# Images written out, direction sums on GpSimd, whole-image loads and two banks for moments, in the stage between scan and attention

**Trace summary.** How to read it: one execution, slowest core, us unless ns; L and a number is a source line. 1 busy time by engine, 2 the same in 40 slices (tenths; PEclk the granted TensorE clock), 3 DMA queues, 4 the chain that set the end, 5 groups by cost and what they waited for, 6 DMA issues and landing times. The chain is left out here.

```text
span 8264.2 us, 140390 instructions
## 1 busy us (share of the span) xinstructions
PE 6999.0 (85%) x42304; PEld 2637.2 (32%) x42304; DVE 7067.2 (86%) x7056; ACT 5293.7 (64%) x7973; POOL 3674.9 (44%) x2645
## 2 busy tenths in 40 slices
PE   6768888888888888888755489999999999999777
PEld 2223333333333333333222223232222322232344
DVE  5559999999999999999845588989888888988788
ACT  3346666666666666666554278888888888888422
POOL 0029999999999999999700000000000000000266
PEclk9989999999999999999877699999999999999999
DMA  3336666666566656666645410101101010100122
GB/s 115 120 122 206 204 202 200 207 203 206 197 206 206 204 199 205 205 203 203 210 171 180 141 33 14 37 26 31 31 25 31 20 37 17 38 26 27 48 66 67
DMA packets 554087, 1010.08 MB, mean 122 GB/s; under 512 B 88298, under 2 KB 321130, under 8 KB 553482
## 3 DMA queue, kind: packets, MB, share of 16 engines
q1 hardware_dynamic: 553756, 1005.35, 37.0%
HBM read 847.82 MB, written 157.25 MB: 122 GB/s over the span
## 5 line engine op out<-in xcount | busy, mean ns | idle before, releaser
L1641 DVE TENSOR_REDUCE at_top<-at_ring 128x2 f32<-128x1024 f32 (+2 forms) x2384 | 2610.0, 1129 | 356.7 <-PE at_ring L1464 222.3
L1588 ACT ACTIVATE at_weights<-at_ring,d 128x1024 f32<-128x1024 f32 (+3 forms) x2304 | 2384.0, 1041 | 518.6 <-PE at_ring L1487 313.5
L923 DVE TENSOR_TENSOR_SCAN ss_h<-ss_ps_decay,ss_carry,ss_drive 128x1024 f32<-128x1024 f32 x1025 | 2408.7, 2350 | 94.8 <-POOL ss_drive L854 57.0
L854 POOL TENSOR_TENSOR ss_drive<-ss_b_sb,ss_dx 128x1024 f32<-128x1024 f32 x1027 | 2418.0, 2355 | 0.1
L769 ACT ACTIVATE ss_ps_decay<-ss_delta,d 128x512 f32 (+1 forms) x2053 | 1399.1, 682 | 1072.1 <-DVE ss_h L923 1072.1
L620 PE MATMUL ss_ps_y<-ss_hc,c 128*128 128x512 f32 x4104 | 1989.6, 599 | 104.9 <-POOL ss_hc L886 104.7
L1634 POOL TENSOR_TENSOR at_o_out<-at_o_sb,at_inverse 128x512 f32<-128x512 f32 x64 | 81.3, 1270 | 3564.1 <-DMA at_inverse<-shares 3564.1
L1535 PE MATMUL at_ps_o<-at_weights,at_v_sb 128*32 128x256 f32 (+2 forms) x16896 | 1372.5, 397 | 14.7 <-ACT at_weights L1588 13.9
L932 DVE TENSOR_TENSOR ss_hc<-ss_h,ss_ps_c 128x832 f32<-128x832 f32 x1025 | 1046.9, 1021 | 41.2
L1474 PE MATMUL at_ring<-at_k_sb,at_q_sb 48*128 48x512 f16 (+3 forms) x4768 | 906.2, 379 | 183.6 <-DVE at_top L1641 47.5
L620 PEld LDWEIGHTS ss_ps_y<-ss_hc,c 128*128 128x128 f32 x4104 | 759.2, 190 | 850.7 <-issue 382.3
(11 more groups left out here) (205 smaller groups left out, 6265.0 us busy)
## 6 DMA issues: line engine op xcount, KB each, us to landing
ss_b_sb<-b_rows SPq DMA_DIRECT2D x1031, 512.0 KB, 3.7
ss_c_sb<-b_rows SPq DMA_DIRECT2D x1028, 96.0 KB, 3.4
cb_y<-scan_out SPq DMA_DIRECT2D x20, 2048.0 KB, 10.5
ss_x_in<-scan_in SPq DMA_DIRECT2D x66, 512.0 KB, 4.7
scan_in<-cf_dir SPq DMA_DIRECT2D x16, 2048.0 KB, 11.6
scan_out<-ss_y_sb SPq DMA_DIRECT2D x64, 512.0 KB, 4.6
ex_att<-attended SPq DMA_DIRECT2D x68, 256.0 KB, 2.7
at_v_sb<-values SPq DMA_DIRECT2D x65, 256.0 KB, 2.9
```

The source lines that it names most:

```text
L854: nc.gpsimd.tensor_tensor(drive[:, n % RING, :], b_sb[:, n % RING, :], dx[:, ds(half(q), STEP)], ALU.mult).then_inc(driven, 1)
L923: nc.vector.tensor_tensor_scan(h[:, n % KEPT, :], decay_of(n), drive[:, n % RING, :], initial=carry[:, ds(((q % SCAN_CHUNKS + SCAN_CHUNKS ...
L1588: nc.scalar.activation(weights[:, x % 2, p, :, off:BANK], ring[place][:, :].rearrange("p (e q) -> p e q", q=BANK)[:, :, off:BANK], ACT.Exp ...
L1641: nc.vector.reduce_max(top[:, :, p, t, kk], ring[slot][:, :].rearrange("p (e q) -> p e q", q=BANK)[:, :, 0:width], AX.X).then_inc(maxed, 1)
```

**Timings so far.**

- time, median of 3 runs: 8262.51 us (8261.87 to 8270.17)
- profiled execution, own time / span: 8266.04 / 8264.2 us
- busy over the whole span: PE, DVE, ACT, POOL: 85%, 86%, 64%, 44%
- mean granted clock of TensorE: 0.961
- first load of `conv_back` issued: 4088.71 us
- first means of image 0, last sum of the stage done: 4128.63, 4647.49 us
- so one image, a quarter of the difference: 129.7 us
- first reduction of attention on Vector: 4675.32 us
- TensorE in one q/k/v chunk at the faster pace (turns 0.66, q 1.02, k 1.02, v 1.05): 3.75 us

**Reference program.**

```python
# y: the scan's four directions; z: gate, l: left branch, both from earlier
wh  = y[:, 1].reshape(B, D_INNER, W, H).transpose(0, 1, 3, 2).reshape(B, D_INNER, L)
iwh = y[:, 3, :, ::-1].reshape(B, D_INNER, W, H).transpose(0, 1, 3, 2).reshape(B, D_INNER, L)
yc = y[:, 0] + y[:, 2, :, ::-1] + wh + iwh
...
mu, var = yc.mean(-1, keepdims=True), yc.var(-1, keepdims=True)
yc = (yc - mu) / jnp.sqrt(var + 1e-05) * ln_g + ln_b
yc = yc * _silu(z)
xr = jnp.einsum('bhwe,de->bhwd', yc, out_proj_w)
...
xr = _silu(_bn(_conv1x1(xr, cv_w), cv_g, cv_b))
out = jnp.concatenate([l, xr], axis=-1)
out = _silu(_bn(_conv1x1(out, cv3_w), cv3_g, cv3_b))
...
t = _to_tokens(out + x)              # then attention on _ln_t(t):
q, k, v = jnp.split(_ln_t(t) @ w_attn, 3, axis=-1)
```

**Change tried.** The loop over the four images is unrolled on every engine. The sums of the directions move from Vector to GpSimd, for all images but the first, and wait for one pair of directions each. The loads of directions for the next image are issued after the products with the gate; loads that wrapped around are gone. Gate and left branch get buffers for a whole image and one load each. The means alternate between two banks of PSUM and so do the variances. One table of functions is named for the logarithms and the exponentials. The low parts of q and k are worked out one chunk later in Vector's order.

```diff
-        gate_in, both, o_ch = (sb(n, [P, 2, BANK]) for n in ("gate_in", "both", "o_ch"))
+        gate_in, both = (sb(n, [P, CHUNKS, BANK]) for n in ("gate_in", "both"))
+        o_ch = sb("o_ch", [P, 2, BANK])
...
+        ps_means, ps_vars = (ps_mean, ps_out), (ps_var, ps_tok)
...
+        y_loaded = (y02_loaded, y13_loaded)
+
+        def add_directions(engine, b, k):
+
+            if k < 2:
+                engine.wait_ge(y_loaded[k], (b + 1) * 32)
+                return engine.tensor_tensor(y[k][:, :], y[k][:, :], y[k + 2][:, ::-1], ALU.add).then_inc(added, 1)
+            engine.wait_ge(added, b * 3 + 2)
+            rows = y[0][:, :].rearrange("p (r s) -> p r s", s=SIDE)
+            return engine.tensor_tensor(rows, rows, y[1][:, :].rearrange("p (s r) -> p r s", r=SIDE), ALU.add).then_inc(added, 1)
...
+            def load_gate(b):
+                sp.dma_start(gate_in[:, :, :].rearrange("p g t -> p (g t)"), gate[b]).then_inc(gate_loaded, 16)
+
+            def load_left(b):
+                sp.dma_start(both[0:HALF, :, :].rearrange("p g t -> p (g t)"), left[b]).then_inc(left_loaded, 16)
+
-            for k in range(DIRS):
+            for k in (0, 2, 1, 3):
                 load_y(0, k)
+            load_gate(0)
+            load_left(0)
             load_x(0)
...
-            with sp.Fori(0, IMAGES) as b:
+            for b in range(IMAGES):
                 first = b * CHUNKS
-                for g in range(CHUNKS):
-                    sp.wait_ge(gated, first + max(g - 1, 0))
-                    sp.dma_start(gate_in[:, g % 2, :], gate[b, :, cols(g)]).then_inc(gate_loaded[g % 2], 16)
...
-                for g in range(CHUNKS):
-                    if g == 2:
-                        sp.wait_ge(gated, first + CHUNKS)
-                    sp.wait_ge(out_done, first + max(g - 1, 0))
-                    sp.dma_start(both[0:HALF, g % 2, :], left[b, :, cols(g)]).then_inc(left_loaded[g % 2], 16)
-                    if g in (3, 5, 7):
-                        load_y((b + 1) % IMAGES, (3, 0, 1)[g // 2 - 1])
-                sp.wait_ge(xr_done, first + CHUNKS)
-                load_y((b + 1) % IMAGES, 2)
-
+                if b + 1 < IMAGES:
+                    sp.wait_ge(gated, first + CHUNKS)
+                    for k in (1, 3, 0):
+                        load_y(b + 1, k)
+                    sp.wait_ge(xr_done, first + CHUNKS)
+                    load_y(b + 1, 2)
...
+                if b + 1 < IMAGES:
+                    load_gate(b + 1)
+                    sp.wait_ge(out_done, first + CHUNKS)
+                    load_left(b + 1)
                 sp.dma_start(tokens.rearrange("(b g) p t -> b p g t", g=CHUNKS)[b],
                              t_tok[:, :, :].rearrange("p (g t) c -> p g (t c)", g=CHUNKS)).then_inc(t_stored, 16)
-                load_x((b + 1) % IMAGES)
...
+                if b + 1 < IMAGES:
+                    load_x(b + 1)
...
+            for b in range(1, IMAGES):                     # GpSimd
+                for k in (1, 0, 2):
+                    add_directions(pool, b, k)
...
+                pe.wait_ge(t_added, first)                 # TensorE
                 for g in range(CHUNKS + 1):
                     if g < CHUNKS:
-                        pe.wait_ge(centred, first + g)
-                        nc.tensor.matmul(ps_mean[:, :], mean, y[0][:, cols(g)], start=True, stop=True).then_inc(mean_done, 1)
+                        pe.wait_ge(centred, first + max(g - 1, 0))
+                        nc.tensor.matmul(ps_means[g % 2][:, :], mean, y[0][:, cols(g)], start=True, stop=True).then_inc(mean_done, 1)
...
-                        pe.wait_ge(log_done, first + g - 1)
-                        nc.tensor.matmul(ps_var[:, :], mean, y[1][:, cols(g - 1)], start=True, stop=True).then_inc(var_done, 1)
+                        pe.wait_ge(log_done, first + max(g - 2, 0))
+                        nc.tensor.matmul(ps_vars[(g - 1) % 2][:, :], mean, y[1][:, cols(g - 1)], start=True, stop=True).then_inc(var_done, 1)
...
+                nc.scalar.preload_act_table_set("natural_log_exp_and_others")   # Scalar, ahead of the squares
...
+                nc.scalar.preload_act_table_set("natural_log_exp_and_others")   # and ahead of the tokens' logarithm
                 nc.scalar.activation(t_log[:, :], moments[:, :, 1], ACT.Ln, bias=eps[:, :]).then_inc(t_log_done, 1)
...
-                for g in range(CHUNKS + 1):                # Vector, q/k/v chunks
+                for g in range(CHUNKS + 2):
...
-                    if g:
-                        h = g - 1
+                    if g > 1:
+                        h = g - 2
                         for s in range(2):
...
-                        if g >= CHUNKS - 2:
-                            add_directions(b + 1, g - (CHUNKS - 2))
```

More of the change, by code:

```diff
@@ L981, in conv_back @@
         ps_qk, ps_v = ((ps_q, ps_k), (ps_var, ps_xr)), ps_mean
-        names = ("y_loaded x_loaded ready added mean_done centred squared var_done log_done rstd_done norm_done scale_done "
+        ps_means, ps_vars = (ps_mean, ps_out), (ps_var, ps_tok)
+        names = ("y02_loaded y13_loaded gate_loaded left_loaded x_loaded ready added mean_done centred squared var_done log_done rstd_done norm_done scale_done "
                  "gated xr_done xr_silu out_done out_silu tok_done t_added stats_done moments_done t_log_done t_rstd_done "
                  "xn_done xn_turned xn_copied q_done k_done v_done hi_done lo_done v_copied t_stored ones_stored").split()
-        (y_loaded, x_loaded, ready, added, mean_done, centred, squared, var_done, log_done, rstd_done, norm_done, scale_done,
+        (y02_loaded, y13_loaded, gate_loaded, left_loaded, x_loaded, ready, added, mean_done, centred, squared, var_done, log_done, rstd_done, norm_done, scale_done,
          gated, xr_done, xr_silu, out_done, out_silu, tok_done, t_added, stats_done, moments_done, t_log_done, t_rstd_done,
          xn_done, xn_turned, xn_copied, q_done, k_done, v_done, hi_done, lo_done, v_copied, t_stored, ones_stored) = map(sem, names)
-        gate_loaded, left_loaded, v_stored, qk_stored = ([sem(f"{n}{i}") for i in range(2)] for n in ("gate_loaded", "left_loaded", "v_stored", "qk_stored"))
+        v_stored, qk_stored = ([sem(f"{n}{i}") for i in range(2)] for n in ("v_stored", "qk_stored"))
         block = ctx.enter_context(nc.Block())
         cols = lambda g: slice(g * BANK, (g + 1) * BANK)
+        y_loaded = (y02_loaded, y13_loaded)
[6 more added lines that the diff above has]
+            return engine.tensor_tensor(rows, rows, y[1][:, :].rearrange("p (s r) -> p r s", r=SIDE), ALU.add).then_inc(added, 1)
         @block.sync
@@ L995, in load_y @@
             def load_y(b, k):
-                sp.dma_start(y[k][:, :].rearrange("p (c t) -> p c t", t=STEP), scan_out[b, k]).then_inc(y_loaded, 16)
+                sp.dma_start(y[k][:, :].rearrange("p (c t) -> p c t", t=STEP), scan_out[b, k]).then_inc(y_loaded[k % 2], 16)
             def load_x(b):
@@ L1036, in _ @@
                                      v_sb[:, i, r].rearrange("p t h v -> p t (h v)")).then_inc(v_stored[i], 16)
+                if b + 1 < IMAGES:
+                    load_gate(b + 1)
+                    sp.wait_ge(out_done, first + CHUNKS)
+                    load_left(b + 1)
                 sp.dma_start(tokens.rearrange("(b g) p t -> b p g t", g=CHUNKS)[b],
                              t_tok[:, :, :].rearrange("p (g t) c -> p g (t c)", g=CHUNKS)).then_inc(t_stored, 16)
-                load_x((b + 1) % IMAGES)
-            sp.wait_ge(y_loaded, 16 * DIRS * (IMAGES + 1))
-            sp.wait_ge(x_loaded, X_COUNT * (IMAGES + 1))
+                if b + 1 < IMAGES:
+                    load_x(b + 1)
+            for k in range(2):
+                sp.wait_ge(y_loaded[k], 32 * IMAGES)
+            sp.wait_ge(gate_loaded, 16 * IMAGES)
+            sp.wait_ge(left_loaded, 16 * IMAGES)
+            sp.wait_ge(x_loaded, X_COUNT * IMAGES)
             sp.wait_ge(t_stored, 16 * IMAGES)
@@ L1060, in _ @@
             cv_out, cv3, qkv = DERIVED.of(d, "cv_out"), WEIGHTS.of(w, "cv3"), WEIGHTS.of(w, "qkv")
-            with pe.Fori(0, IMAGES) as b:
+            for b in range(IMAGES):
                 first = b * CHUNKS
@@ L1065, in _ @@
                 pe.wait_ge(lo_done, 2 * first)
+                pe.wait_ge(t_added, first)
                 for g in range(CHUNKS + 1):
                     if g < CHUNKS:
-                        pe.wait_ge(centred, first + g)
-                        nc.tensor.matmul(ps_mean[:, :], mean, y[0][:, cols(g)], start=True, stop=True).then_inc(mean_done, 1)
+                        pe.wait_ge(centred, first + max(g - 1, 0))
+                        nc.tensor.matmul(ps_means[g % 2][:, :], mean, y[0][:, cols(g)], start=True, stop=True).then_inc(mean_done, 1)
                     if g:
                         pe.wait_ge(squared, first + g)
-                        pe.wait_ge(log_done, first + g - 1)
```

(28 more changed lines are left out.)

**Effect.** The kernel now needs 1.6% less time.

The changed kernel takes 8136.5 us (median of 4 runs, 8132.3 to 8140.8), where the kernel before, on the same chips, took 8264.4 (8261.9 to 8270.2): a ratio of 0.9843, 95% interval 0.9828 to 0.9857, that is 127.8 us less. The profiled execution's span is 8135.4 us.

What follows compares the result with a forecast made beforehand. The prediction took a chain of waits between engines, in the stage between scan and attention, to bound the kernel. Savings of 56, 40, 16, 28, 4 and 6 us sum to 150 us, giving 8112 us, range 8080 to 8160.

Steps and rivals of the forecast that it cites:

- what leaves the chain of waits shortens the kernel: Stage between scan and attention: waits between engines, not one full engine, set 129.7 us an image, four times over.
- sums of directions off Vector's path: Between an image's last blocks: Vector's sums delay TensorE's next means; moving them to GpSimd saves 14 us an image, 56 us.
- gate and left branch loaded whole: Loads ahead of need remove TensorE's 6.8 us and Vector's 4.2 us waits: about 10 us an image, 40 us.
- moments in two banks, fewer table loads: Moments of each image: TensorE's two matmuls already fill most of a chunk's 2.05 us, so 4 us an image, 16 us.
- low parts one chunk later: Blocks of q, k, v: one can come near TensorE's 3.75 us instead of 4.96; 7 us an image, 28 us.
- start of the stage: Before the first image: the first pair of directions is added while the second lands, saving some 4 us.
- end of the stage: After the last image: loads for an image that doesn't exist are gone, saving 6 us.
- should be hidden: GpSimd's sums, 34 us, run beside some 65 us of the image before, after its gate products have freed the buffers.
- The one way to a slower kernel: GpSimd's three sums take over 105 us an image, every next image waits: some 8285 us; slower by over 0.2%: 0.03.
- the 3.75 us of a chunk: TensorE's time for a q/k/v block, which the forecast said a block could come near, instead of 4.96 us.
- the wait of one image: TensorE's 6.8 us for the left branch and Vector's 4.2 for the gate, taken as about 10 us an image.

**Why the prediction was right, and which terms were mis-sized.**

The forecast was 150 us less, 8112 us, in a range of 8080 to 8160; the kernel got 127.8 us faster, to 8136.5. Direction and range held, and so did the argument that what leaves the chain of waits shortens the kernel. The largest part of the gain is the place of the low parts: with them put back alone the kernel took 8177.5 us, 41 more. One large term of the forecast, the sums of the directions, brought next to nothing. That the total still fell in the range is in part luck, since other terms were too small. The six terms:

| what | forecast | measured, and how |
|---|---|---|
| sums of directions off Vector's path | 56 us | about 1: with the sums put back on Vector the kernel took 8123.3 us, with GpSimd's sums cut to 64 columns 8079.9, so they cost 14.5 us in each of three images on Vector, 58 for four; but on GpSimd they cost 8136.5 - 8079.9 = 56.6 |
| gate and left branch loaded whole | 40 us | 28 by loading them by chunk again (8112.3 against 8084.1 us); some 7 more in the last image, whose useless loads are gone (43.4 against 36.2 us, from the traces) |
| moments in two banks, fewer table loads | 16 us | some 26, from the traces alone, the two not separated: 24.0 us to 17.4 in an image (24.0 to 17.5 in the first, whose sums Vector forms in both kernels) |
| low parts one chunk later | 28 us | 41, by putting them back |
| start of the stage | 4 us | 5.0 (40.1 to 35.1 us from the last constants to the first centring), from the traces |
| end of the stage | 6 us | 1.7 (27.8 to 26.1 us from Vector's last work to attention), from the traces |

These come to about 110 of the 128 us. Some terms were measured on different ground (the loads on a kernel without the delay told below), so they need not add up exactly. For most of the rest the traces suggest a reason, which no run tests: beside low parts in their old place the sums cost more on Vector than 14.5 us. With only the low parts put back, the last image, which has no sums beside it, took 40.8 us from its first normalisation to its last low part, where the second image of the kernel before took 50.2; from there to the next image's first centring that kernel took 9.5 us and the other 1.4. Both differences together are an estimated 17 to 18 us an image, some 12 us more in four images than at 14.5.

The step that failed is this one: GpSimd's sums, an estimated 34 us beside some 65 us of other work, "should be hidden". They were shorter than estimated (8.9, 8.8 and 10.9 us, 28.5 together), and no image waited for their result, which in the second image came 32 us ahead of the next first centring. The cost came another way, a hold: while GpSimd computed the second and third sum, Vector's next instruction, the normalisation of the tokens, stood still until the sum had ended, 8.70 us and then 11.01 instead of 0.34. With the sums cut to 64 columns the kernel took 8079.9 us: the hold cost 56.6 us in three images, as much as the move was forecast to bring. With the sums back on Vector it took 8123.3. The move to GpSimd, taken alone, thus made the kernel slower by some 13 us rather than faster (the stage took 458.0 us in the one trace, 443.3 in the other), and the gain comes from the other parts: 41 us from the place of the low parts, 28 from the loads, about 26 from the moments, and some 15 because the last image no longer forms sums that nobody reads. The 15 are inferred from what one image's sums cost on Vector.

The one way to a slower kernel that the prediction named, sums of over 105 us on GpSimd for which the next image waits, looked for their cost in the wrong place. Nor does it add up: with 65 us hidden, 40 us in each of three images would take 120 of the 150 us, and the kernel would still be faster.

What is held depends on operands. With the normalisation rewritten so that its second tensor lies in PSUM, and the sums on GpSimd in full, nothing was held, and the kernel took 8084.1 us; the same instruction with that tensor in SBUF took 8134.9. The residual (one tensor from SBUF, one from PSUM) and the statistics ran at full speed beside GpSimd's first sum.

The Trainium skill, page "SBUF — State Buffer", section "Who interferes with whom", says that Vector's second pair of ports to SBUF is the only one GpSimd has, that `tensor_scalar` can run in a mode that takes both pairs, that an instruction with two inputs from SBUF needs the shared read port, and that whoever comes second stands still for the whole of the other's instruction. The runs agree on each point that they touch: the held forms (21.17 and 21.13 us for eight), the form that isn't held (2.15 us), and the sum that began 0.19 us ahead of the first normalisation. For the second one the order isn't shown: its record starts 0.08 us before that of the third sum. With the sums' measured lengths that rule gives an estimated hold of about 20 us in each of three images, against the 14 us an image that the move takes off Vector's path.

The low parts were worth more than forecast because the floor was wrong: the 3.75 us of a chunk, added up from TensorE's listed durations, isn't one. The chunks now run at 3.05 us, since those durations overlap: TensorE is busy for the whole 3.05 us, at a granted clock of 1.00, as the clock also was at 4.96 us. For the loads, the wait of one image was multiplied by four. With gate and left branch loaded by chunk again, the first three images took 9.3 to 10.4 us longer and the last, which has no loads of directions among its chunks, 2.2: so a good part of the wait seems to come from those loads and not from the chunks, though no run moved them alone.

**What to carry to other kernels.**

Before work is moved from Vector to GpSimd, look up what Vector does in the very stretch where GpSimd will run: an instruction of Vector with two tensors in SBUF, or a `tensor_scalar` from SBUF to SBUF, can stand still for the whole length of each GpSimd instruction, and the profile then shows it as a long busy time, not as a wait. Moving one operand to PSUM took the hold away here, and the instruction itself stayed at 0.34 us. And in a chain of short steps on several engines, try the order of one engine's program: here it gave 41 us, more than the larger buffers for the loads with their 28.

**What the runs showed of the hardware.**

- A Vector instruction of 0.34 us lasted 7.58 to 11.01 us while GpSimd added 4096 columns, and it counted as busy time. Where two sums followed each other within 0.1 us, one instruction ended between them and the next lasted until the end of the second sum.
- GpSimd's own sums were not slowed by Vector: 8.84 us beside normalisations that were not held, 8.80 beside held ones.
- Reading one operand with a step of 64 columns cost GpSimd less in proportion than Vector: 10.85 us against 8.80 for the sums that read it backwards (1.23 times), where Vector needs 7.12 against 4.42 (1.61 times).
